# First attention with fp32 scores in 32-row tiles, masked before the product, and fp32 output projection and logits

## The chip, the core and the metric

The kernel runs on one core of a Trainium2 chip. The metric is the device time of one execution in microseconds, lower is better.

## What is computed

A batch of 2 sequences of 2048 tokens, 256 channels, goes through four layers with residual sums: causal linear attention, a mixture of eight experts, window attention, and the mixture again. The change touches the first one and the router logits computed at its end. Cut to what matters:

```python
q = feature_map(layernorm(x) @ wq)      # 16 heads of 16, elu(t) + 1
k = feature_map(layernorm(x) @ wk)
v = layernorm(x) @ wv
def step(carry, qkv):                   # over the tokens, in order
    S_kv = S_kv + einsum('bhd,bhe->bhde', kt, vt)
    z = z + kt
    num = einsum('bhd,bhde->bhe', qt, S_kv)
    den = einsum('bhd,bhd->bh', qt, z)[..., None] + EPS
    return (S_kv, z), num / den
x = x + outs @ wo
logits = layernorm(x) @ gate_w.T        # for the mixture that follows
```

## The kernel before, in words

`linear_attention` handles 32 tiles of 128 tokens. Inside a tile the recurrence becomes products: scores k·q of every head, masked by `causal`, times the values (`attend`, L723), plus the queries times the running `state` (L744), which is brought forward by L591. All engines run the same software pipeline, written out by hand: `looped` calls `slot(i, p)` for i from -2 to 33, and slot i holds, in a fixed order for each engine, steps of tiles i-2 to i+3. So every engine's queue is in program order, with semaphores between the engines. There are no planners; a step that waits holds up all that stands behind it on its engine.

On PE, slot i before: QKV product of tile i+1 (L206, fp16 high and low parts, six matmuls of 512 and six of 256 columns), state product of tile i (L744), transposes of `xn` (L703), scores groups 0 and 1 (L715), transposes of the attention output (L769), then `attend` groups and scores groups 2 and 3 in turn with the k·v product (L781), transposes of `o`, of `xn2` and of the queries (all L703), output projection (L206 on `wo`), sixteen fp16 transposes of `stack` for keys and queries (L825, L833), logits (L206 on `wg`). The scores are made exact enough by splitting: `stack` holds for each head the high part, high part, low part and zero (queries) and high, low, high, zero (keys) in fp16, so that a pair of heads lies on 128 partitions and one head on 64. The same splitting into high and low fp16 parts serves the output projection and the logits: ACT writes the high half (L661, L667) and DVE the low half by subtraction (L538, L572).

On DVE the slot holds the features (L509), four masks (L610) from two PSUM banks used in turn, the division (L521 to L525), splits (L530, L538, L547, L565, L567, L572), the k·v mask (L554), the residual sum `x1` (L579) with its statistics (L584, L596), the state update (L591) and both normalisations (L603, L498). On ACT it holds exponential and relu (L635, L636), `v` (L641), copies, and the three copies of transposed operands (L677, L681, L691). GpSimd computes the reciprocal standard deviations and, in some slots, prepares tables for later layers (`prepare_pool`). Before the first product, `w` and `w_o` are split (L624, L626, L615, L617).

## Time and profile before

| what | us |
|---|---|
| median of 3 runs (1103.48 to 1106.71) | 1104.36 |
| the profiled execution | 1105.89 |
| its span, first to last instruction | 1104.0 |
| mean granted TensorE clock, as a share of 2.4 GHz | 0.878 |
| first layer, from the start to its last logits copy | 391 |

The profile lists PE (matmul), PEld (weight load), DVE (VectorE), ACT (ScalarE), POOL (GpSimd) and SP (the queue of DMA issues). A matmul on fp32 operands leaves two records, so `x8` of L744 is four matmuls; a transpose leaves one. An idle time in brackets names what ended it. A timeline row may merge several instructions of one line: its length then runs from the first start to the last end.

### The profile page before, as it was taken

What the parts mean: (1) busy time and instruction counts of PE and PEld (TensorE: products, weight loads), DVE (VectorE), ACT (ScalarE), POOL (GpSimd) and SP (SyncE); (2) the same over time, 40 slices, a digit from 0 to 9 for tenths busy, and PEclk for the clock granted to TensorE, in tenths of its full rate; (3) what the DMA queues carried; (4) which work ended last, traced back from release to release, by engine and by line L of the source; (5) the groups of instructions that cost most, each with busy time, mean ns of one, the idle gap of its engine ahead of it and who ended that gap; (6) DMA issues with size and microseconds to landing.
All of it is one profiled execution on the core that took longest, in us unless ns stands there. A gap on an engine that the chain in (4) does not pass through costs nothing. (4 is left out here: it accounts for less than half of the span.)

```text
span 1104.0 us, 23270 instructions
## 1 busy us (share of the span) xinstructions
PE 791.3 (72%) x7494; PEld 540.3 (49%) x7494; DVE 681.0 (62%) x2570; ACT 440.7 (40%) x1071; POOL 440.8 (40%) x638
## 2 busy tenths in 40 slices
PE   3899999889999700299704899999999981029970
PEld 2565656556565500277502555555555550027750
DVE  3778787777878677721103777777777756772110
ACT  3454545545454410022103566666666651002210
POOL 1231112222111120277843555556555542026884
PEclk9999999989999955589865999999999995558986
DMA  8300000000000000045545121222222210003554
GB/s 284 113 31 20 29 19 30 21 21 30 21 29 20 30 15 0 16 88 81 80 47 183 60 75 59 73 72 75 75 71 73 70 53 15 1 25 76 81 81 47
DMA packets 63471, 63.17 MB, mean 57 GB/s; under 512 B 14483, under 2 KB 56854, under 8 KB 63382
## 3 DMA queue, kind: packets, MB, share of 16 engines
q1 hardware_dynamic: 51094, 45.01, 12.7%
q0 software_dynamic: 12288, 17.05, 9.5%
q8 instruction: 47, 0.77, 0.3%
q14 instruction: 42, 0.34, 0.1%
HBM read 33.98 MB, written 28.05 MB: 56 GB/s over the span
## 5 line engine op out<-in xcount | busy, mean ns | idle before, releaser
L465 POOL TENSOR_TENSOR la_veps<-la_mv,eps 128x1 f32<-128x1 f32 x32 | 8.1, 254 | 254.3 <-DVE la_mv L596 254.3
L610 DVE TENSOR_TENSOR la_sc<-bank,la_causal 128x512 f32<-128x512 f32 x128 | 84.8, 683 | 6.4 <-PE bank L715 6.2
L206 PE MATMUL bank<-la_w,la_xT 128*128 128x256 f16 (+1 forms) x384 | 69.9, 333 | 7.8 <-DVE la_xT L530 7.8
L1357 POOL TENSOR_TENSOR wa_vw<-wa_kw,wa_nw 128x640 f32<-128x640 f32 x32 | 40.8, 1276 | 64.8 <-DVE wa_nw L1470 64.8
L723 PE MATMUL bank<-la_sc,la_v 128*32 128x128 f32 x1024 | 55.2, 288 | 14.7 <-DVE la_sc L610 11.8
L1687 PE MATMUL bank<-ident,wa_xn 128*128 128x128 f32 x128 | 27.3, 296 | 51.0 <-ACT wa_xn L1604 31.3
L952 POOL DMA_INDIRECT ma_rows<-rows_a,index x32 | 34.7, 1085 | 65.8 <-DVE index L1185 56.6
L965 POOL DMA_INDIRECT out_dram<-mb_y,index x32 | 50.8, 1586 | 20.1 <-issue 9.0
L1350 POOL TENSOR_TENSOR wa_qkw<-wa_kw,wa_qk 128x640 f32<-128x640 f32 x32 | 49.3, 1540 | 21.7 <-DMA wa_kw<-knear 21.5
L965 POOL DMA_INDIRECT middle<-ma_y,index x32 | 50.8, 1587 | 17.3 <-issue 8.7
L952 POOL DMA_INDIRECT mb_rows<-rows_b,index x32 | 31.6, 987 | 65.2 <-DVE index L1185 55.7
L1206 DVE TENSOR_SCALAR ma_y<-bank,ma_rows 128x256 f32<-128x256 f32 x32 | 14.0, 480 | 67.9 <-DMA middle<-ma_y,index 34.9
L1206 DVE TENSOR_SCALAR mb_y<-bank,mb_rows 128x256 f32<-128x256 f32 x32 | 14.0, 480 | 67.4 <-PE bank L1060 36.8
L206 PEld LDWEIGHTS bank<-la_w,la_xT 128*128 128x128 f16 x384 | 35.8, 99 | 34.0 <-DVE la_wo L617 8.2
L206 PE MATMUL bank<-w,wa_xT 128*128 128x512 f16 x192 | 50.7, 403 | 1.0 <-DVE wa_xT L1437 0.9
L661 ACT ACTIVATE la_oT<-bank 128x256 f16<-128x256 f32 x32 | 12.3, 384 | 88.5 <-PE bank L703 88.5
L673 ACT ACTIVATE la_outT<-bank 128x512 f32<-128x512 f32 x32 | 19.1, 598 | 67.9 <-PE bank L723 67.9
L509 DVE SCALAR_TENSOR_TENSOR la_qk<-la_ex,la_relu 128x512 f32<-128x512 f32 x32 | 24.8, 776 | 30.4 <-ACT la_relu L636 30.4
L995 ACT ACTIVATE ma_xT<-bank 128x512 f32<-128x512 f32 x16 | 9.5, 593 | 84.9 <-PE bank L1038 84.9
L995 ACT ACTIVATE mb_xT<-bank 128x512 f32<-128x512 f32 x16 | 9.5, 594 | 82.5 <-PE bank L1038 82.5
L1687 PEld LDWEIGHTS bank<-ident,wa_xn 128*128 128x128 f32 x128 | 13.4, 146 | 57.4 <-issue 53.4
L1408 DVE TENSOR_REDUCE wa_mparts<-bank 128x3 f32<-128x384 f32 x64 | 33.8, 530 | 11.9 <-PE bank L1753 11.9
(365 smaller groups left out, 2506.2 us busy)
## 6 DMA issues: line engine op xcount, KB each, us to landing
wa_kw<-knear SPq DMA_DIRECT2D x32, 320.0 KB, 2.8
middle<-la_x SPq DMA_DIRECT2D x32, 128.0 KB, 1.7
rows_a<-la_xn SPq DMA_DIRECT2D x32, 128.0 KB, 1.7
out_dram<-wa_x SPq DMA_DIRECT2D x32, 128.0 KB, 2.2
rows_b<-wa_xn SPq DMA_DIRECT2D x32, 128.0 KB, 1.7
x_sb<-in_x_dram SPq DMA_DIRECT2D x7, 512.0 KB, 8.3
x_sb<-middle SPq DMA_DIRECT2D x7, 512.0 KB, 7.8
knear<-wa_qk SPq DMA_DIRECT2D x32, 80.0 KB, 1.6
```

What stands on the lines that cost most here:

```text
L206: last = pe.matmul(out, x[:, n, c, :], w[:, m, c, :], start=((n, m, c) == terms[0]), stop=((n, m, c) == terms[-1] and not after))
L509: dve.scalar_tensor_tensor(qk[:, q, :], ex[:, q, :], 1.0, relu[:, q, :], ALU.min, ALU.add).then_inc(feat_d, 1)
L610: dve.tensor_tensor(sc[:, g, :, :], SC[g % 2][:, :].rearrange("p (h t) -> p h t", t=P), causal[:, :].unsqueeze(1).broadcast_to([P, 4, P]), ...
L673: act.activation(outT[:, q, :, :], O[:, :].rearrange("p (g t) -> p g t", g=4), ACT.Copy).then_inc(outT_d, 1)
L723: last = pe.matmul(O[32 * j:32 * j + 32, g * P:(g + 1) * P], v1[:, q, 4 * g + j, :], sc[:, g, j, :], start=False, stop=True, skip_group_ch ...
L952: pool.indirect_dma_start(out=rowsb[:, u % RING, s, :], out_offset=None, in_=rows, in_offset=bass.IndirectOffsetOnAxis(ap=index[:, e, PART ...
L965: pool.indirect_dma_start(out=total, out_offset=bass.IndirectOffsetOnAxis(ap=index[:, e, PART * half + s:PART * half + s + 1], axis=0), in ...
L1206: last = dve.tensor_scalar(y[:, u % YRING, s, :], DB[:, s * D:(s + 1) * D], rowsb[:, u % RING, s, D + e:D + e + 1], None, ALU.mult)
L1350: pool.tensor_tensor(qkw[:, :, :], kw[:, r, :, :], qk[:, q, 0:NEAR_D].unsqueeze(1).broadcast_to([P, BACK, NEAR_D]), ALU.mult).then_inc(qkw ...
L1357: pool.tensor_tensor(vw[:, :, :].rearrange("p w (h d) -> p (w h) d", d=HD), kw[:, r, :, :].rearrange("p w (h d) -> p (w h) d", d=HD), nw[: ...
L1408: dve.reduce_max(mparts[:, 0, n:WIDE:2], (MA, MB)[n][:, 0:PAIRS * P].rearrange("p (h s) -> p h s", s=P), AX.X).then_inc(red_d, 1)
L1687: last = pe.transpose(bank[:, c * P:(c + 1) * P], src[:, c * P:(c + 1) * P], k.ident[:, :])
```

## The change

- The scores are fp32 products on 32 partitions, which hold two heads of 16. The queries are stored twice in `qP`, with one head of each pair zeroed by a scale of 0 or 1 per partition (`parity`); so one matmul of 256 columns gives the scores of two heads, and the masks come ahead of the product. Eight such matmuls make a tile's scores, into four banks, one for each group of 32 partitions. `stack`, `kS`, `qS`, their sixteen transposes, three splits and two wide copies go; queries and keys are transposed once, in fp32 (four transposes).
- Output projection and logits are fp32 products (two matmuls each); the high and low splits of `oT`, `x2T` and `w_o` go.
- Both normalisations move from DVE to ACT as an activation with scale and bias per partition; DVE computes the bias (`drop`, `drop2`).
- `attend` does all 16 matmuls together, behind all four masks. The order of the slot on PE, DVE and ACT is new, and the bank `T` takes turns in k·v product, output transposes, `o` transposes and output projection.

PE, an early slot before, its first half (QKV of tile i+1, then the state product and the scores of tile i, and the output transposes of tile i-1):

```order
L206 MATMUL bank<-la_w,la_xT 128x512 x6
L206 MATMUL bank<-la_w,la_xT 128x256 x6
L744 MATMUL bank<-la_qT,la_state 128x128 x4
L703 MATMUL bank<-ident,la_xn 128x128 x2
L715 MATMUL bank<-la_qS,la_kS 128x128 x8
L769 MATMUL bank<-ident,la_outT 128x128 x4
L723 MATMUL bank<-la_sc,la_v 32x128 x4
L715 MATMUL bank<-la_qS,la_kS 128x128 x4
L781 MATMUL bank<-la_v,la_qk 128x136 x2
```

Scores, masks and values of a tile alternate here, and the QKV product of the next tile comes first. PE, the same slot of the changed kernel (its own line numbers), all but its last row, the logits product L786:

```order
L705 MATMUL bank<-la_qP,la_kT 128x256 x8
L715 MATMUL bank<-la_v,la_qk 128x136 x2
L206 MATMUL bank<-la_w,la_xT 128x512 x6
L206 MATMUL bank<-la_w,la_xT 128x256 x6
L735 MATMUL bank<-la_qT,la_state 128x128 x4
L746 MATMUL bank<-ident,la_outT 128x128 x4
L686 MATMUL bank<-ident,la_xn 128x128 x2
L758 MATMUL bank<-ident,la_qk 128x128 x4
L686 MATMUL bank<-ident,la_o 128x128 x2
L693 MATMUL bank<-la_sc,la_v 32x128 x16
L686 MATMUL bank<-ident,la_xn 128x128 x2
L780 MATMUL bank<-la_wo,la_oT 128x256 x2
```

The scores and the k·v product now stand ahead of the QKV product, and the values product stands behind the transposes of the features and of `o`.

ACT, the same slot of the changed kernel, from the QKV product's results to the transposed operands; before, L653, L681 and L691 stood among these:

```order
L626 ACTIVATE la_ex<-bank 128x512
L627 ACTIVATE la_relu<-bank 128x512
L632 ACTIVATE la_v<-bank 128x16x16
L642 ACTIVATE la_xn<-la_x,la_drop,la_rstd 128x256
L649 ACTIVATE la_xT<-bank 128x256
L658 ACTIVATE la_qP<-bank,la_none,la_parity 128x2x128 x2
L659 ACTIVATE la_kT<-bank 128x256
L665 ACTIVATE la_oT<-bank 128x256
L669 ACTIVATE la_qT<-bank 128x256
L675 ACTIVATE la_x2T<-bank 128x256
```

The copy of `oT`, on which the output projection waits, stands behind the three copies of queries and keys.

The diff, cut to its core:

```diff
+        ROWS = 4
...
-        w_o16 = sb("wo16", [P, 2, C, D], fp16)
...
+        parity = sb("parity", [P, 2])
+        none = sb("none", [P, 1])
...
-        stack = sb("stack", [P, 2, 2, H, 4, HD], fp16)
-        qS = sb("qS", [P, 2, H // 2, P], fp16)
-        kS = sb("kS", [P, 2, H // 2, P], fp16)
...
+        kT = sb("kT", [P, 2, C, P])
+        qP = sb("qP", [P, 2, C, 2, P])
+        sc = sb("sc", [P, ROWS, 4, P])
...
-        oT = sb("oT", [P, 2, 2, C, P], fp16)
+        oT = sb("oT", [P, 2, C, P])
...
-        x2T = sb("x2T", [P, 2, 2, C, P], fp16)
...
         pre = Prepared(nc)
-        X, QK, V, TQ, TK, S0, S1, O = k.bank
-        SC = [S0, S1]
+        X, QK, T, O = k.bank[0:4]
+        SC = k.bank[4:8]
...
+                def masked_scores(t, r):
+                    dve.wait_ge(sc_p, t * ROWS + (r + 1))
+                    if later(t, 1):
+                        dve.wait_ge(out_p, t)
+                    dve.tensor_tensor(sc[:, r, :, :], SC[r][:, :].rearrange("p (h t) -> p h t", t=P),
+                                      causal[:, :].unsqueeze(1).broadcast_to([P, 4, P]), ALU.mult).then_inc(sc_d, 1)
...
+                        dve.tensor_scalar(drop[:, q, 0:1], mv[:, q, 0:1], rstd[:, q, 0:1], -1.0, ALU.mult, ALU.mult).then_inc(drop_d, 1)
+                    if active(i):
+                        masked_scores(i, 0)
...
-                        dve.tensor_scalar(xn2[:, q, :], x1[:, q, :], mv2[:, q, 0:1],
-                                          rstd2[:, q, 0:1], ALU.subtract, ALU.mult).then_inc(xn2_d, 1)
...
+                        dve.tensor_scalar(drop2[:, q, 0:1], mv2[:, q, 0:1], rstd2[:, q, 0:1], -1.0, ALU.mult, ALU.mult).then_inc(drop2_d, 1)
+                    if active(i):
+                        masked_scores(i, 2)
+                        masked_scores(i, 3)
...
-                        dve.wait_ge(oT_d, t + 1)
-                        dve.tensor_tensor(oT[:, q, 1, :, :], TQ[:, 0:D].rearrange("p (c t) -> p c t", c=C),
-                                          oT[:, q, 0, :, :], ALU.subtract).then_inc(olo_d, 1)
...
-                        qv = qk[:, q, :].rearrange("p (n h d) -> p n h d", n=2, h=H)
-                        dve.tensor_copy(stack[:, q, 0, :, 0:2, :],
-                                        qv[:, 0, :, :].unsqueeze(2).broadcast_to([P, H, 2, HD])).then_inc(hi_d, 1)
...
-                        dve.tensor_tensor(stack[:, q, 0, :, 2, :], qv[:, 0, :, :], stack[:, q, 0, :, 0, :],
-                                          ALU.subtract).then_inc(lo_d, 1)
-                        dve.tensor_tensor(stack[:, q, 1, :, 1, :], qv[:, 1, :, :], stack[:, q, 1, :, 0, :],
-                                          ALU.subtract).then_inc(lo_d, 1)
...
-                        dve.tensor_tensor(x2T[:, q, 1, :, :], X[:, 0:D].rearrange("p (c t) -> p c t", c=C),
-                                          x2T[:, q, 0, :, :], ALU.subtract).then_inc(x2lo_d, 1)
...
-                        dve.scalar_tensor_tensor(x1[:, q, :], TQ[:, 0:D], 1 / WS,
-                                                 k.x[:, bass.ds(t, 1), :].squeeze(1), ALU.mult, ALU.add).then_inc(x1_d, 1)
-                    t, q = i - 1, (p + 1) % 2
-                    if active(t):
+                        dve.tensor_tensor(x1[:, q, :], T[:, 0:D], k.x[:, bass.ds(t, 1), :].squeeze(1), ALU.add).then_inc(x1_d, 1)
...
-                dve.scalar_tensor_tensor(w_o16[:, 1, :, :], w_o[:, :, :], WS, w_o16[:, 0, :, :], ALU.mult,
-                                         ALU.subtract).then_inc(w_lo, 1)
...
                 act.wait_ge(w_loaded, 48)
                 act.activation(w16[:, 0, :, :], w[:, :, :], ACT.Copy, scale=WS).then_inc(w_hi, 1)
-                act.wait_ge(wo_loaded, 16)
-                act.activation(w_o16[:, 0, :, :], w_o[:, :, :], ACT.Copy, scale=WS).then_inc(w_hi, 1)
...
+                        act.activation(outT[:, q, :, :], O[:, :].rearrange("p (g t) -> p g t", g=4), ACT.Copy).then_inc(outT_d, 1)
...
+                        act.activation(xn[:, q, :], k.x[:, bass.ds(t, 1), :].squeeze(1), ACT.Identity, bias=drop[:, q, 0:1],
+                                       scale=rstd[:, q, 0:1]).then_inc(xn_d, 1)
...
+                    t, q = i - 2, p
+                    if active(t):
...
+                        act.activation(xn2[:, q, :], x1[:, q, :], ACT.Identity, bias=drop2[:, q, 0:1],
+                                       scale=rstd2[:, q, 0:1]).then_inc(xn2_d, 1)
...
-                        act.wait_ge(feat_d, t + 1)
...
-                        act.activation(stack[:, q, 1, :, 0:3:2, :],
-                                       qk[:, q, D:2 * D].rearrange("p (h d) -> p h d", h=H).unsqueeze(2).broadcast_to([P, H, 2, HD]),
-                                       ACT.Copy).then_inc(hi_d, 1)
+                        act.wait_ge(qkT_p, t + 1)
...
+                        queries = QK[:, 0:D].rearrange("p (c t) -> p c t", c=C)
+                        for b in range(2):
+                            act.activation(qP[:, q, :, b, :], queries, ACT.Identity, bias=none[:, :], scale=parity[:, b:b + 1])
+                        act.activation(kT[:, q, :, :], QK[:, D:2 * D].rearrange("p (c t) -> p c t", c=C), ACT.Copy).then_inc(pair_d, 1)
...
-                        act.activation(oT[:, q, 0, :, :], TQ[:, 0:D].rearrange("p (c t) -> p c t", c=C), ACT.Copy).then_inc(oT_d, 1)
+                        act.activation(oT[:, q, :, :], halves(T), ACT.Copy).then_inc(oT_d, 1)
...
+                        act.activation(qT[:, q, :, :], queries, ACT.Copy).then_inc(qT_d, 1)
...
-                        act.activation(outT[:, q, :, :], O[:, :].rearrange("p (g t) -> p g t", g=4), ACT.Copy).then_inc(outT_d, 1)
...
-                        act.activation(kS[:, q, :, :], TK[:, :].bitcast(fp16).rearrange("p (h t) -> p h t", t=P), ACT.Copy).then_inc(kS_d, 1)
...
-                        act.activation(k.logits[:, bass.ds(t, 1), :].squeeze(1), X[:, 0:E], ACT.Copy, scale=1 / WS).then_inc(lg_d, 1)
...
-                        act.activation(qS[:, q, :, :], TQ[:, :].bitcast(fp16).rearrange("p (h t) -> p h t", t=P), ACT.Copy).then_inc(qS_d, 1)
+                        act.activation(x2T[:, q, :, :], halves(X), ACT.Copy).then_inc(x2T_d, 1)
...
-                def scores(t, q, g):
...
-                    r = 64 * (g % 2)
-                    for j in range(4):
-                        h = head(g, j)
-                        last = pe.matmul(SC[g % 2][:, j * P:(j + 1) * P], kS[r:r + 64, q, h // 2, :],
-                                         qS[r:r + 64, q, h // 2, :], start=True, stop=True)
-                    last.then_inc(sc_p, 1)
...
-                def attend(t, q, g):
...
-                    pe.wait_ge(sc_d, t * 4 + (g + 1))
-                    for j in range(4):
-                        last = pe.matmul(O[32 * j:32 * j + 32, g * P:(g + 1) * P], v1[:, q, 4 * g + j, :],
-                                         sc[:, g, j, :], start=False, stop=True, skip_group_check=True)
+                def attend(t, q, rows_of):
+                    pe.wait_ge(sc_d, t * ROWS + (max(rows_of) + 1))
+                    for g in range(4):
+                        for r in rows_of:
+                            last = pe.matmul(O[32 * r:32 * r + 32, g * P:(g + 1) * P], v1[:, q, 4 * g + r, :],
+                                             sc[:, r, g, :], start=False, stop=True, skip_group_check=True)
                     return last

                 def slot(i, p):
+                    t, q = i, p
+                    if active(t):
+                        pe.wait_ge(pair_d, t + 1)
+                        if later(t, 1):
+                            pe.wait_ge(sc_d, t * ROWS)
+                        for c in range(C):
+                            for r in range(ROWS):
+                                last = pe.matmul(SC[r][:, c * 2 * P:(c + 1) * 2 * P], kT[32 * r:32 * r + 32, q, c, :],
+                                                 qP[32 * r:32 * r + 32, q, c, :, :].rearrange("p b t -> p (b t)"), start=True, stop=True)
+                                if c == C - 1:
+                                    last.then_inc(sc_p, 1)
...
+                        if later(t, 4):
+                            pe.wait_ge(lg_d, t - 3)
+                        split_product(pe, X[:, 0:D], xT[:, q, :, :, :], w16[:, :, :, 2 * D:3 * D]).then_inc(v_p, 1)
...
-                        transpose2(X, xn[:, q, :], xT_p)
-                    t, q = i, p
-                    if active(t):
-                        pe.wait_ge(qS_d, t + 1)
-                        pe.wait_ge(kS_d, t + 1)
-                        scores(t, q, 0)
-                        scores(t, q, 1)
...
-                    t, q = i, p
-                    if active(t):
-                        pe.wait_ge(v_d, t + 1)
-                        attend(t, q, 0)
-                        scores(t, q, 2)
...
+                    t, q = i + 2, p
+                    if active(t):
+                        pe.wait_ge(xn_d, t + 1)
+                        if later(t, 1):
+                            pe.wait_ge(v_d, t)
+                        transpose2(X, xn[:, q, :], xT_p)
+                    t, q = i + 1, (p + 1) % 2
+                    if active(t):
+                        pe.wait_ge(feat_d, t + 1)
+                        for n in range(2 * C):
+                            last = pe.transpose(QK[:, n * P:(n + 1) * P], qk[:, q, n * P:(n + 1) * P], k.ident[:, :])
+                        last.then_inc(qkT_p, 1)
...
-                        transpose2(TQ, o[:, q, :, :].rearrange("p h d -> p (h d)"), oT_p)
+                        transpose2(T, o[:, q, :, :].rearrange("p h d -> p (h d)"), oT_p)
+                    if active(i):
+                        attend(i, p, range(ROWS)).then_inc(out_p, 1)
...
-                        pe.wait_ge(olo_d, t + 1)
-                        split_product(pe, TQ[:, 0:D], oT[:, q, :, :, :], w_o16[:, :, :, :]).then_inc(y_p, 1)
...
-                        transpose2(V, qk[:, q, 0:D], qT_p)
...
-                        for h in range(H // 2):
-                            last = pe.transpose(TK[:, :].bitcast(fp16)[:, h * P:(h + 1) * P],
-                                                stack[:, q, 1, 2 * h:2 * h + 2, :, :].rearrange("p h n d -> p (h n d)"), k.ident16[:, :])
-                        last.then_inc(kS_p, 1)
...
-                        for h in range(H // 2):
-                            last = pe.transpose(TQ[:, :].bitcast(fp16)[:, h * P:(h + 1) * P],
-                                                stack[:, q, 0, 2 * h:2 * h + 2, :, :].rearrange("p h n d -> p (h n d)"), k.ident16[:, :])
-                        last.then_inc(qS_p, 1)
+                        pe.wait_ge(oT_d, t + 1)
+                        for c in range(C):
+                            last = pe.matmul(T[:, 0:D], oT[:, q, c, :], w_o[:, c, :], start=(c == 0), stop=(c == C - 1))
+                        last.then_inc(y_p, 1)
...
-                        pe.wait_ge(x2lo_d, t + 1)
-                        split_product(pe, X[:, 0:E], x2T[:, q, :, :, :], k.wg16[:, :, :, :], all_terms=True).then_inc(lg_p, 1)
+                        pe.wait_ge(x2T_d, t + 1)
+                        for c in range(C):
+                            last = pe.matmul(X[:, 0:E], x2T[:, q, c, :], k.wg[:, c, :], start=(c == 0), stop=(c == C - 1))
+                        last.then_inc(lg_p, 1)
...
-                pe.wait_ge(w_lo, 2)
-                looped(pe, slot, -1, LOOPS, 33, 4, 2)
+                pe.wait_ge(w_lo, 1)
+                pe.wait_ge(wo_loaded, 16)
```

## Rows read from the trace of the kernel before

**Rows 1.** Timeline of DVE: the state update L591 of tiles 0, 5, 6, 31.
```profile
32.68 0.50 DVE L591 SCALAR_TENSOR_TENSOR la_state<-la_state,la_keep,la_kv 128x272 f32<-128x272 f32 x1
...
88.87 0.50 DVE L591 SCALAR_TENSOR_TENSOR la_state<-la_state,la_keep,la_kv 128x272 f32<-128x272 f32 x1
...
99.94 0.50 DVE L591 SCALAR_TENSOR_TENSOR la_state<-la_state,la_keep,la_kv 128x272 f32<-128x272 f32 x1
...
380.50 0.50 DVE L591 SCALAR_TENSOR_TENSOR la_state<-la_state,la_keep,la_kv 128x272 f32<-128x272 f32 x1
```

**Rows 2.** Windows of 10 us: busy us of each engine, clock, DMA share, GB/s.
```profile
90.00:100.00 10.00, 9.06 (x105) 6.12 (x104) 7.86 (x21) 4.75 (x11) 1.18 (x3) 1.00 0.04 15
```

**Rows 3.** Timeline of PE in one slot (start, us, engine, line, count).
```profile
89.09 2.11 PE L206 MATMUL bank<-la_w,la_xT 128*128 128x512 f16 x12
...
91.04 1.06 PE L744 MATMUL bank<-la_qT,la_state 128*128 128x128 f32 x8
...
91.93 0.38 PE L703 MATMUL bank<-ident,la_xn 128*128 128x128 f32 x2
...
92.58 0.66 PE L769 MATMUL bank<-ident,la_outT 128*128 128x128 f32 x4
...
94.11 0.73 PE L781 MATMUL bank<-la_v,la_qk 128*128 128x136 f32 x4
...
94.77 0.43 PE L723 MATMUL bank<-la_sc,la_v 128*32 128x128 f32 x8
...
95.12 0.22 PEld L715 LDWEIGHTS bank<-la_qS,la_kS 64*128 64x128 f16 x4 [0.20 <-issue]
```

**Rows 4.** Timeline of ACT and DVE in the same slot.
```profile
90.58 0.60 ACT L635 ACTIVATE la_ex<-bank 128x512 f32<-128x512 f32 x1
...
91.08 0.59 ACT L636 ACTIVATE la_relu<-bank 128x512 f32<-128x512 f32 x1
...
91.70 0.69 DVE L509 SCALAR_TENSOR_TENSOR la_qk<-la_ex,la_relu 128x512 f32<-128x512 f32 x1 [0.67 <-ACT la_relu L636]
...
92.68 1.29 DVE L610 TENSOR_TENSOR la_sc<-bank,la_causal 128x512 f32<-128x512 f32 x2 [0.28 <-PE bank L715]
...
93.88 0.17 DVE L521 TENSOR_SCALAR la_den<-bank 128x16 f32<-128x16 f32 x1
...
94.37 0.42 DVE L525 TENSOR_TENSOR la_o<-bank,la_rden 128x256 f32<-128x256 f32 x1
...
99.02 0.42 DVE L579 SCALAR_TENSOR_TENSOR la_x<-bank,x_sb 128x256 f32<-128x256 f32 x1
...
99.15 0.38 ACT L677 ACTIVATE la_qT<-bank 128x256 f32<-128x256 f32 x1
...
99.49 1.02 ACT L681 ACTIVATE la_kS<-bank 128x1024 f16<-128x1024 f16 x1
```

**Rows 5.** Timeline of ACT and PE in the window-attention stage.
```profile
702.71 0.59 ACT L1596 ACTIVATE wa_xn<-wa_x,wa_drop,wa_rstd 128x256 f32<-128x256 f32 x1
...
703.20 0.59 ACT L1604 ACTIVATE wa_xn<-x_sb,wa_drop,wa_rstd 128x256 f32 x1
...
707.85 1.03 PE L1806 MATMUL bank<-w_p,wa_oT 128*128 128x256 f32 x4
...
710.62 0.61 PE L1832 MATMUL bank<-wg,wa_x2T 128*128 128x8 f32 x4
...
710.98 0.26 PEld L1692 LDWEIGHTS bank<-ident,wa_stack 128*128 128x128 f16 x3
```

**Rows 6.** Windows of 10 ns: L723 matmuls in flight (x) while eight records issue.
```profile
205.07:205.08 0.01, 0.01 (x4) 1.00 0.00 0
...
205.21:205.22 0.01, 0.01 (x8) 1.00 0.00 0
```

**Rows 7.** Timeline of DVE: one feature instruction beside a large GpSimd one.
```profile
237.55 2.48 DVE L509 SCALAR_TENSOR_TENSOR la_qk<-la_ex,la_relu 128x512 f32<-128x512 f32 x1 [1.06 <-ACT la_relu L636]
```

**Rows 8.** Timeline of the first QKV product: its weight load and what it waited for.
```profile
16.13 0.14 PEld L206 LDWEIGHTS bank<-la_w,la_xT 128*128 128x128 f16 x2 [8.22 <-DVE la_wo L617]
```

More of the change, by code:

```diff
@@ L423, in slot @@
                         sp.dma_start(x_base[bass.ds(t * P, P), :], x1[:, q, :]).then_inc(x1_s, 16)
[L424 to L426 removed]
+                looped(sp, slot, 1, LOOPS, TILES + 1, 4, 2)
                 sp.wait_ge(w_loaded, 48)
@@ new lines, in slot @@
+                    t, q = i, p
+                    if active(t):
+                        pe.wait_ge(v_d, t + 1)
+                        if later(t, 2):
+                            pe.wait_ge(x1_d, t - 1)
+                        for c in range(C):
+                            last = pe.matmul(T[:, c * E * (HD + 1):(c + 1) * E * (HD + 1)].rearrange("p (h n) -> p h n", h=E),
+                                             qk[:, q, D + c * P:D + (c + 1) * P],
+                                             v1[:, q, c * E:(c + 1) * E, 0:HD + 1], start=True, stop=True)
+                        last.then_inc(kv_p, 1)
```

308 lines of the change are left out of this document (124 added, 184 removed).

## The prediction

> **What bounds the kernel now.** The change touches only the first layer, so I began with how that layer is paced. The state update L591 runs once a tile, from 32.68 us for tile 0 to 380.50 us for tile 31: 347.8 us over 31 intervals, 11.22 us each on average, 11.07 us in an undisturbed pair [rows 1]. The windows show PE busy for 9.06 of 10 us at clock 1.00, the level of 2.4 GHz, DVE 7.86, ACT 4.75 [rows 2]. No engine is full: PE waits for masks and splits and is the nearest to full. The slot must therefore be walked through in the order of the queues, which is what I did for the new one. Later layers are the same code and simply start earlier.
>
> **Prices.** Four fp32 matmuls of 128 columns (L744) hold PE from 91.04 to 91.93 us, 0.22 us each [rows 3]; so one of 256 columns costs 0.445 us, two 0.89. The same product in the window layer agrees: two of 256 columns end after 1.03 us with their drain [rows 5]. The QKV product takes 1.95 us (89.09 to 91.04); the k·v product 0.66 with what follows it, of which 2 x 136 columns at this price are 0.47. Transposes: four in 0.66 us with a drain of about 0.28, so 0.125 each, 0.25 for two and 0.5 for four [rows 3]. `attend` of four matmuls of 128 columns leads to the next load after 0.35 us (94.77 to 95.12), where their price side by side would be 0.22: so a change of array layout costs 0.13 to 0.19 (the rest of the k·v row), and I take 0.15. Logits with four fp32 records free PE after 0.36 us [rows 5].
>
> The unknown is how the eight scores matmuls of 256 columns on 32 partitions run. One after another they cost 8 x 0.445 = 3.56 us, four side by side 0.89. No row has fp32 on 32 partitions. The nearest one is `attend`, which splits the array by columns into four: four records are in flight within 0.02 us and all eight 0.14 us later [rows 6], four at a time. I take 0.89, since the four row groups write four different banks, and keep 3.56 as the other end. The Trainium skill (TensorE: Matmul & The Clock Gate, Measured speedup vs the span model) gives 3.07 times for four row tiles instead of 4. By that the scores would take 3.56 / 3.07 = 1.16 us, 0.27 more a tile, and the forecast would be 9 us later; no run here shows it yet.
>
> **The walk of one slot,** from PE's start of the scores of tile i. PE: scores 0.89, layout 0.15, k·v 0.47, so QKV of tile i+1 at 1.51. State product at 3.46, output transposes of i-1 at 4.35, `xn` transposes at 4.85, feature transposes of i+1 at 5.10 if the features are there. They are: exponential starts 1.49 after QKV and relu 0.50 later, 0.59 long, features 0.62 after relu's start and 0.69 long [rows 3, 4]: 1.51 + 1.49 + 0.50 + 0.62 + 0.69 = 4.81. The feature transposes free PE at 5.60. The division starts when the output transposes have landed, 4.35 + 0.66 + 0.03 = 5.04, and takes 0.91 us to the end of L525 [rows 4], so `o` is ready at 5.95 and **PE waits 0.4 us** for it. From 6.0: `o` transposes 0.25, layout 0.15, values 16 x 0.22 / 4 = 0.89, layout 0.15, `xn2` transposes 0.25, so the output projection may start at 7.69. Its operand: feature transposes landed 5.10 + 0.66 = 5.76; ACT then does two copies with scale and bias by pointer, which follow each other by 0.49 us [rows 5], one plain copy 0.34, and `oT` 0.38 [rows 4]: 5.80 + 0.98 + 0.34 + 0.38 = 7.50. Just in time. Then projection 0.89, logits 0.36, layout 0.15: next slot at 9.1 us. Of it 8.7 us are PE's own work.
>
> DVE nearly ties. The projection lands 1.03 after 7.69, at 8.72; `x1` to the state update is 0.92 (99.02 to 99.94) [rows 1, 4], then state, statistics and `drop` about 0.6: the first mask starts about 10.3, 1.2 into the next slot, when the scores are out. Four masks at 0.6, the k·v mask 0.4 and `drop2` 0.1 put the features at 4.1, where relu ends. DVE's sum is about 7.4 us and ACT's 6.6, both with slack elsewhere. The normalisations that go to ACT (0.59 instead of 0.41 on DVE) lie in ACT's idle 2 us ahead of the exponential, at the slot's start; if that cover were gone they would push the exponential, hence the features, one for one. DVE loses five splits of 0.42 us and two normalisations. SP's DMAs keep their number (xn2 of i-2 is now issued ahead of x1 of i-1), GpSimd gains waits only on work done two tiles earlier.
>
> **The sum.** Before, 31 intervals at 11.1 us would be 344; the actual 347.8 hold some 4 us of disturbance (one L509 stretched to 2.48 us beside a large GpSimd instruction [rows 7]), which I keep. After: 31 x 9.1 + 4 = 286. Gain 62 us. Prologue: the first QKV waits for the split of `w_o` on DVE, at 16.13 us [rows 8]. That split and its copy on ACT go; but tile 0's normalisation and transposes now stand behind the split of `w`. Between nothing and 3 us, I take 2. The drain after tile 31 loses two subtractions and gets longer fp32 products: zero, between -1 and +1. So 1105.9 - 64 = 1042 against the profiled execution; the median of the runs is 1.5 us below that execution, hence **1040 us**.
>
> **Rivals.**
> 1. *Row groups do not overlap* (slower). If fp32 matmuls on different 32-partition groups run one after another, scores cost 3.56 instead of 0.89: +2.67 us in each slot, all on PE, which has no slack before the QKV product. 32 x 2.67 = 85 us, so 1125 us. The break-even is at 0.89 + 2.0 = 2.9 us per tile of scores. Against it: the column groups do overlap [rows 6]. For it: that is another split. 8%.
> 2. *Overlap by two only.* A matmul's second fp32 record must wait for its first, and if the queue starts in strict order this blocks the next group: each starts 0.22 after the last, 8 x 0.22 + 0.22 = 2.0 us, +1.1 a tile, 1075 us. Against: four records within 0.02 us in [rows 6]. The Trainium skill (same page, The mechanism) says that matmuls start and end strictly in program order; by that rule this rival would hold, and the trace here disagrees for column groups. 10%.
> 3. *A longer round trip.* PE's 0.4 us wait grows: the chain features, transposes, three copies, `oT`, projection, `x1`, state, masks has no slack over 0.2 us, and each hop can cost more than I took. At 9.6 us a slot the time is 1056. 15%.
> 4. *No wait at all,* 8.7 us a slot: 1028. 7%.
> The forecast itself has 60%, with 0.2 us a slot of error, 1033 to 1047. That the change would not do what it says is excluded by the order of the instructions.
>
> **How the numbers follow.** Range 1022 to 1070: it holds cases 3 and 4 and the forecast, and leaves out the serial case, most of case 2, and surprises. A measurement of this kernel tells 0.3% (3.3 us) from no change. Faster holds in all cases but the first: 0.9; slower 0.09; same 0.01.
>
> **What would show it.** The state update once per 9.1 us, at clock 1.00; eight score matmuls (sixteen records) issued within about 1.0 us; PE idle only ahead of the `o` transposes, about 0.4 us, released by DVE; `oT` done just before the projection; ACT's scaled copies 0.59 us long. Wrong if the scores take 2 us or more, if ACT ends the wait ahead of the scores or the projection, or if later layers change length.

## The result and the profile after

The changed kernel takes 1040.32 us (median of 4 runs, 1035.13 to 1040.60), the kernel before 1105.53 us (4 runs, 1103.48 to 1107.22) on the same chip; the ratio is 0.9399 with a 95% interval of 0.937 to 0.9429. The forecast was 1040. The profiled execution is the shortest of them, 1035.13 us with a span of 1033.2, 5 us below the median; the run "again" below gives a trace nearer to the median.

The state update, now L583, is the row to begin with, as in [rows 1]. Timeline of VectorE (DVE), tiles 0, 9, 10 and 31:

```profile
27.23 0.47 DVE L583 SCALAR_TENSOR_TENSOR la_state<-la_state,la_keep,la_kv 128x272 f32<-128x272 f32 x1
...
111.26 0.50 DVE L583 SCALAR_TENSOR_TENSOR la_state<-la_state,la_keep,la_kv 128x272 f32<-128x272 f32 x1
...
120.32 0.51 DVE L583 SCALAR_TENSOR_TENSOR la_state<-la_state,la_keep,la_kv 128x272 f32<-128x272 f32 x1
...
309.85 0.50 DVE L583 SCALAR_TENSOR_TENSOR la_state<-la_state,la_keep,la_kv 128x272 f32<-128x272 f32 x1
```

31 intervals take 282.6 us (309.85 - 27.23) where they took 347.8 [rows 1]: 9.12 us each, 9.06 where nothing disturbs. So 65.2 of the 70.8 us between the two spans are here; tile 0 comes 5.45 us sooner, and from the last state update to the next layer's first VectorE instruction it is 12.54 us instead of 11.99. From there to the end both traces agree within 1 us (710.8 and 711.5).

Not all of the 65.2 us is work that went. One interval of the trace before is 14.65 us long, its neighbours 11.16: the stretched feature instruction of [rows 7] makes TensorE wait 2.10 us for the masks behind it, and the granted clock of the 7 us that hold the end of this wait and what follows is 0.53, near the lower of its two levels (1.2 GHz). Timeline and window of before:

```profile
240.78 0.65 PE L723 MATMUL bank<-la_sc,la_v 128*32 128x128 f32 x8 [2.10 <-DVE la_sc L610]
```

```profile
240.00:247.00 7.00, 6.22 (x46) 3.82 (x47) 4.55 (x12) 1.40 (x3) 0.14 (x1) 0.53 0.00 0
```

The trace after has no such interval, and that is 3.5 us of the difference.

One slot on TensorE (PE), the counterpart of [rows 3]. In the brackets: idle time before the row, and what ended it.

```profile
110.36 1.15 PE L705 MATMUL bank<-la_qP,la_kT 32*128 32x256 f32 x16
...
111.44 0.73 PE L715 MATMUL bank<-la_v,la_qk 128*128 128x136 f32 x4
...
112.01 2.11 PE L206 MATMUL bank<-la_w,la_xT 128*128 128x512 f16 x12
...
113.96 1.06 PE L735 MATMUL bank<-la_qT,la_state 128*128 128x128 f32 x8
...
114.85 0.60 PE L746 MATMUL bank<-ident,la_outT 128*128 128x128 f32 x4
...
115.29 0.38 PE L686 MATMUL bank<-ident,la_xn 128*128 128x128 f32 x2
...
115.52 0.66 PE L758 MATMUL bank<-ident,la_qk 128*128 128x128 f32 x4
...
116.47 0.44 PE L686 MATMUL bank<-ident,la_o 128*128 128x128 f32 x2 [0.29 <-DVE la_o L544]
...
116.83 1.08 PE L693 MATMUL bank<-la_sc,la_v 128*32 128x128 f32 x32
...
118.12 1.03 PE L780 MATMUL bank<-la_wo,la_oT 128*128 128x256 f32 x4
```

Only one wait is left, that ahead of the `o` transposes, 0.26 to 0.45 us from slot to slot. From one start to the next the scores take 1.08 us (110.36 to 111.44), the QKV product 1.95, the state product 0.89. What VectorE and ScalarE do meanwhile, beside [rows 4]:

```profile
114.00 0.59 ACT L627 ACTIVATE la_relu<-bank 128x512 f32<-128x512 f32 x1
...
114.79 0.68 DVE L532 SCALAR_TENSOR_TENSOR la_qk<-la_ex,la_relu 128x512 f32<-128x512 f32 x1
...
115.49 0.17 DVE L538 TENSOR_SCALAR la_den<-bank 128x16 f32<-128x16 f32 x1
...
115.99 0.42 DVE L544 TENSOR_TENSOR la_o<-bank,la_rden 128x256 f32<-128x256 f32 x1
...
116.35 1.02 ACT L658 ACTIVATE la_qP<-bank,la_none,la_parity 128x256 f32<-128x256 f32 x2 [0.26 <-PE bank L758]
...
117.53 0.39 ACT L665 ACTIVATE la_oT<-bank 128x256 f32<-128x256 f32 x1
...
119.39 0.42 DVE L574 TENSOR_TENSOR la_x<-bank,x_sb 128x256 f32<-128x256 f32 x1 [2.10 <-PE bank L780]
```

The division (L538 to L544) starts as soon as the features (L532) are done, and also just as the output transposes (L746, 114.85 + 0.60) have landed: two causes within 0.05 us. Which of them holds it this view can't say; the experiments do.

Windows, of before and of after (busy us of PE, weight loads, DVE, ACT, POOL, then the granted clock, DMA share, GB/s). Before:

```profile
100.00:180.00 80.00, 73.29 (x823) 48.55 (x820) 64.25 (x167) 42.75 (x89) 12.41 (x34) 1.00 0.08 25
```

After:

```profile
100.00:180.00 80.00, 77.05 (x811) 59.98 (x810) 60.28 (x160) 51.74 (x125) 17.29 (x90) 1.00 0.09 30
```

At full clock (2.4 GHz) in both, TensorE's idle share fell from 8% to 4%. Per tile that is about 0.9 us of idle time before and 0.34 after; the rest of the 2.0 us a tile is TensorE's work that went.

### The profile page after: what moved, and what is told of

It is laid out like the page before. It is cut to its first block and busy times, and to the rows that moved or that the text cites. A ratio compares the mean times of both kernels' runs of the same rounds, so it can differ in the third digit from the quotient of the medians.

```text
span 1033.2 us, 21943 instructions
## 1 busy us (share of the span) xinstructions
PE 743.8 (72%) x6854; PEld 539.8 (52%) x6854; DVE 607.7 (59%) x2410; ACT 438.5 (42%) x1134; POOL 436.5 (42%) x638
## 5 line engine op out<-in xcount | busy, mean ns | idle before, releaser
L459 POOL TENSOR_TENSOR la_veps<-la_mv,eps 128x1 f32<-128x1 f32 x32 | 6.2, 195 | 151.7 <-DVE la_mv L566 151.7
L901 POOL DMA_INDIRECT mb_rows<-rows_b,index x32 | 34.8, 1086 | 65.5 <-DVE index L1134 56.3
L901 POOL DMA_INDIRECT ma_rows<-rows_a,index x32 | 31.8, 992 | 65.4 <-DVE index L1134 56.0
L574 DVE TENSOR_TENSOR la_x<-bank,x_sb 128x256 f32<-128x256 f32 x32 | 13.6, 425 | 68.9 <-PE bank L780 68.9
L206 PEld LDWEIGHTS bank<-la_w,la_xT 128*128 128x128 f16 x384 | 37.9, 99 | 27.4 <-issue 3.1
L469 POOL TENSOR_TENSOR la_veps<-la_mv,eps 128x1 f32<-128x1 f32 x32 | 6.1, 190 | 80.5 <-DVE la_mv L588 80.3
L1568 ACT ACTIVATE wa_qk<-bank 128x416 f32<-128x416 f32 x32 | 16.6, 517 | 55.4 <-PE bank L209 55.4
L686 PE MATMUL bank<-ident,la_xn 128*128 128x128 f32 x128 | 26.8, 292 | 16.0 <-ACT la_xn L619 12.7
```

Source lines behind the costliest of these rows:

```text
L206: last = pe.matmul(out, x[:, n, c, :], w[:, m, c, :], start=((n, m, c) == terms[0]), stop=((n, m, c) == terms[-1] and not after))
L686: last = pe.transpose(bank[:, c * P:(c + 1) * P], src[:, c * P:(c + 1) * P], k.ident[:, :])
L901: pool.indirect_dma_start(out=rowsb[:, u % RING, s, :], out_offset=None, in_=rows, in_offset=bass.IndirectOffsetOnAxis(ap=index[:, e, PART ...
```

## The experiments

All times have the kernel before beside them on the same chip, 1105.3 to 1106.6 us in its medians. A slot's length is read from one state update to the next, where nothing else disturbs it. The edits are shown cut to their core; `[...]` and words behind `#` stand for code that is left out.

### The changed kernel again

> The changed kernel itself once more, to have its times and a second trace beside the others of this chip. Theory: 9.06 us a slot, 1035 to 1041 us in every execution. The first trace was of an execution of 1035.1 us while four others took 1038.9 to 1040.6, with a mean clock of 0.878 against 0.872 to 0.875. Theory A: the slower ones hold one stretch at clock 0.50 after a stall of PE of about 2 us, as the kernel before had one at 238 to 248 us, and the new trace, if it is of 1038 us or more, shows it. Theory B: the later layers are longer by 5 us and the first one ends at 321 us all the same.

1039.8 us (1038.67 to 1040.97), ratio 0.9411 (0.9387 to 0.9435). Neither theory had the place of the 5 us. The slots in the middle are the same 9.06 us, at clock 1.00. But tile 0's state update is at 30.77 us instead of 27.23, and the last interval is 9.61 instead of 8.12 us. Timeline of ScalarE in the execution shown above, and then in this one:

```profile
8.44 1.48 ACT L599 ACTIVATE la_w<-la_w 128x1536 f16<-128x1536 f32 x1 [3.70 <-DMA la_w<-in_wv_dram]
```

```profile
10.36 1.48 ACT L599 ACTIVATE la_w<-la_w 128x1536 f16<-128x1536 f32 x1 [5.43 <-DMA la_w<-in_wv_dram]
```

The weights' transfer landed 1.9 us later. Most of the rest is the clock after all, in short stretches (windows of this run):

```profile
23.00:26.00 3.00, 2.87 (x21) 1.97 (x22) 0.96 (x3) 0.95 (x3) 0.24 (x1) 0.62 1.09 372
...
310.00:313.00 3.00, 3.00 (x37) 2.44 (x38) 0.00 (x0) 1.25 (x3) 0.00 (x0) 0.58 0.00 0
```

TensorE was granted little more than its lower level (1.2 GHz) twice: in the first slots, and behind the drain's wait for `o`, of 2.02 us in either trace. The wait in the execution shown above, with the window behind it, and then the wait in this one:

```profile
306.11 0.44 PE L686 MATMUL bank<-ident,la_o 128*128 128x128 f32 x2 [2.02 <-DVE la_o L544]
```

```profile
307.00:310.00 3.00, 2.64 (x36) 2.16 (x26) 1.01 (x3) 1.05 (x3) 0.00 (x0) 1.00 0.00 0
```

```profile
309.56 0.44 PE L686 MATMUL bank<-ident,la_o 128*128 128x128 f32 x2 [2.02 <-DVE la_o L544]
```

So the same idle time was followed by the low clock in one execution and not in the other.

This trace gives the change's sum nearer to the median: tile 0 -1.9 us, 31 intervals 284.0 instead of 347.8 (-63.8), the way to the next layer +0.8: -64.9. The later layers take 710.2 us in it instead of 711.5.

### Scores one after another

```diff
-  kT[32 * r:32 * r + 32, q, c, :],
+  kT[0:32, q, c, :],
-  qP[32 * r:32 * r + 32, q, c, :, :]
+  qP[0:32, q, c, :, :]
```

> All eight scores matmuls read partitions 0 to 31 instead of four different groups of 32, so that none can run beside another; the scores of three groups in four are those of the wrong heads, the work is otherwise the same. This builds the slower rival. If PE's program order sets the slot, the scores take 3.56 us instead of 0.89, the slot 9.06 + 2.67 = 11.7 us and the kernel 1038 + 85 = 1123 us, slower than before (1105). If the chain through DVE and ACT set the slot and PE had slack, less: 10.5 us a slot and about 1085.

1164.69 us (1162.78 to 1165.56), ratio 1.0537 (1.0505 to 1.0568): slower than the kernel before. Sixteen records on one row group, timeline of TensorE:

```profile
140.33 3.72 PE L705 MATMUL bank<-la_qP,la_kT 32*128 32x256 f32 x16
...
143.98 0.75 PE L715 MATMUL bank<-la_v,la_qk 128*128 128x136 f32 x4
144.55 3.79 PE L206 MATMUL bank<-la_w,la_xT 128*128 128x512 f16 x12
```

The scores take 3.65 us to the next start, 2.57 more than the 1.08 us of the four groups. Slots that nothing else disturbs are 11.63 us (116.29 to 127.92, say), 2.57 more than 9.06. But the mean is 13.05 (35.04 to 439.47 over 31 intervals), and the reason stands in the next row, the QKV product at 144.55, of the same size as always: 3.79 us instead of 2.11. The windows have the clock:

```profile
140.00:144.00 4.00, 4.00 (x22) 3.22 (x20) 2.35 (x6) 1.11 (x3) 0.74 (x2) 1.00 0.10 33
144.00:147.00 3.00, 3.00 (x11) 1.41 (x11) 2.15 (x5) 0.00 (x0) 0.00 (x0) 0.59 0.00 0
```

TensorE has work without a gap in both windows, in the first one nearly all of it on a quarter of the array's rows, and in the second the clock is 0.59, near the lower level. It does not fall in every slot: 12 of the 31 intervals are 11.35 to 11.82 us long, with the same scores. So serial scores cost 125 us against the changed kernel, 82 of them by the scores' length (32 x 2.57), the rest, some 43, in the slots with the low clock.

### Two row groups at a time

```diff
+  kT[32 * (r % 2):32 * (r % 2) + 32, q, c, :],
+  qP[32 * (r % 2):32 * (r % 2) + 32, q, c, :, :]
```

> The score products of the row groups 2 and 3 use the keys and queries of groups 0 and 1 (so eight of the sixteen heads get other scores), and only two 32-row groups of the array have work at a time. If the time of the scores goes by the number of groups side by side, they take 8 x 0.445 / 2 = 1.8 us instead of 1.07 us of issue, and the slot becomes 9.9 us with the clock at full speed: 25 us more, 1065 us. The open question from the run serial is the clock: if it falls whenever fewer than four groups work, stretches at half speed appear here as well and the time is over 1080 us; if it falls only as far as the work per time does, it stays up.

1067.36 us (two runs, 1066.53 and 1068.18), ratio 0.9655 (0.9634 to 0.9676). Timeline of TensorE, and a window:

```profile
121.80 2.00 PE L705 MATMUL bank<-la_qP,la_kT 32*128 32x256 f32 x16
123.73 0.73 PE L715 MATMUL bank<-la_v,la_qk 128*128 128x136 f32 x4
```

```profile
140.00:150.00 10.00, 9.64 (x99) 7.61 (x95) 6.94 (x18) 5.81 (x16) 1.57 (x5) 1.00 0.08 26
```

1.93 us of scores, slots of 9.91 us, clock 1.00. One group 3.65, two 1.93, four 1.08 us: the time goes by the number of groups at work (3.56, 1.78 and 0.89 at 0.445 a product), plus 0.1 to 0.2 us. In this run the clock is 1.00 from 32 to 330 us; in the run with one group it fell again and again. These two runs show that much, not why.

### The order in which the groups are issued

```diff
-  for c in range(C):
-      for r in range(ROWS):
+  for r in range(ROWS):
+      for c in range(C):
```

> The eight scores matmuls issued group by group (both halves of group 0, then of group 1, ...) instead of half by half. If the queue starts matmuls in strict program order, the second half of a group waits for the first and holds up the next group: about 5 x 0.445 = 2.2 us instead of 0.9, +1.3 us a slot, 1080 us. If matmuls of a free group are pulled ahead, no change within 3 us (1035 to 1042).

1038.96 us (1036.70 to 1040.09), ratio 0.9404 (0.9377 to 0.9432), slots of 9.07 to 9.08 us. L705 takes 1.17 us:

```profile
111.75 1.17 PE L705 MATMUL bank<-la_qP,la_kT 32*128 32x256 f32 x16
```

Within 0.05 us of the first start four products are in flight (window of 20 ns, L705 alone), although the second product of group 0 stands ahead of those of the other groups in the program:

```profile
111.78:111.80 0.02, 0.02 (x4) 1.00 0.00 0
```

A group's second product right behind its first costs 0.02 us. So a product that must wait for its own rows does not hold back the other groups noticeably.

### The values product ahead of the `o` transposes

```diff
+  if active(i):
+      attend(i, p, range(ROWS)).then_inc(out_p, 1)
   t, q = i - 1, (p + 1) % 2
   if active(t):
       pe.wait_ge(o_d, t + 1)
       transpose2(T, o[...], oT_p)
-  if active(i):
-      attend(i, p, range(ROWS)).then_inc(out_p, 1)
```

> The 16 values matmuls of tile i ahead of the transposes of o of tile i-1, so that PE has work in its wait for o. If that wait is what makes the slot 9.06 and not 8.7 us: 8.75 us a slot, 10 us less, 1028. If ACT's chain (three copies, then oT) sets the start of the output projection as well, the wait only moves to the projection: oT lands at about 7.6 us of the slot instead of 7.5, 9.0 to 9.2 us a slot, 1036 to 1042.

1037.20 us (1035.60 to 1039.09), ratio 0.9387 (0.9362 to 0.9412), slots of 9.00 to 9.07 us. The wait for `o` is gone and stands ahead of the projection:

```profile
111.22 1.13 PE L780 MATMUL bank<-la_wo,la_oT 128*128 128x256 f32 x4 [0.26 <-ACT la_oT L665]
```

With `o` transposed later, its copy on ScalarE comes too late for the projection instead. A second, shorter wait stands ahead of the feature transposes, for VectorE's features:

```profile
108.71 0.66 PE L758 MATMUL bank<-ident,la_qk 128*128 128x128 f32 x4 [0.16 <-DVE la_qk L532]
```

The wait has only moved, and the interval of the ratio overlaps that of the changed kernel.

### Logits into the gap, in two places

Both kernels compute the logits of tile i-3 instead of i-2 in a slot, in a score bank, so that TensorE has 0.4 us of work with nothing to wait for. "fill" puts it between the `xn2` transposes and the projection of the order just shown; "fill_o" between the feature and the `o` transposes of the changed kernel's order. ScalarE's copy of the logits moves with them, behind that of `oT`.

```diff
-  t, q = i - 2, p                      # behind the projection
+  t, q = i - 3, (p + 1) % 2            # in the gap
   if active(t):
       pe.wait_ge(x2T_d, t + 1)
       for c in range(C):
-          last = pe.matmul(X[:, 0:E], x2T[:, q, c, :], k.wg[:, c, :], ...)
+          last = pe.matmul(SC[3][:, 0:E], x2T[:, q, c, :], k.wg[:, c, :], ...)
```

> The values product stands ahead of the o transposes as in the run attend_first, and the logits of tile i-3 (one slot later than in the changed kernel) stand between the xn2 transposes and the output projection, in a score bank that the masks have left. My theory says that the slot of 9.07 us is 8.7 us of TensorE's own work and one wait of 0.3 to 0.5 us on the chain o, its transposes, oT; the logits then cover that wait: slots of 8.7 to 8.8 us, some 10 us less over 31 slots, 1026 to 1032 us. The rival says that the round through VectorE (x1, state, masks, features, division) is the true bound at about 9.05 us: then the wait comes back ahead of the scores or the o transposes and the time stays at 1036 to 1041 us.

> The same logits of tile i-3 stand between the feature transposes and the o transposes, with the values product behind them as in the changed kernel. If only the wait ahead of the o transposes bounds, slots of 8.75 us and 1028 us. But here o, its transposes, the values product, the projection and x1 follow each other: 6.1 us on VectorE from x1 to o and 2.8 us on TensorE from o to the end of the projection are 8.9 us, so by my theory this one gets slots of 8.9 us, some 5 us less than the changed kernel and slower than fill by 4 to 6 us: 1031 to 1036 us. If the order of the two makes no difference, the round is not what bounds.

fill: 1036.89 us (1035.12 to 1039.47), ratio 0.9373 (0.9352 to 0.9395). fill_o: 1036.93 us (1035.57 to 1038.84), ratio 0.938 (0.9361 to 0.9399). The number of my theory fell for fill, and the rival's holds: its slots are 8.96 to 9.07 us. In fill_o they are 8.84 to 9.02; it was expected at 1031 to 1036 us and slower than fill, and is neither. In both the wait sits ahead of the feature transposes now. Timeline of TensorE and VectorE in fill:

```profile
117.89 0.66 PE L760 MATMUL bank<-ident,la_qk 128*128 128x128 f32 x4 [0.19 <-DVE la_qk L532]
118.47 1.08 PE L693 MATMUL bank<-la_sc,la_v 128*32 128x128 f32 x32
...
120.40 1.13 PE L788 MATMUL bank<-la_wo,la_oT 128*128 128x256 f32 x4
```

```profile
112.70 0.42 DVE L574 TENSOR_TENSOR la_x<-bank,x_sb 128x256 f32<-128x256 f32 x1 [2.13 <-PE bank L788]
...
117.15 0.69 DVE L532 SCALAR_TENSOR_TENSOR la_qk<-la_ex,la_relu 128x512 f32<-128x512 f32 x1
...
121.77 0.42 DVE L574 TENSOR_TENSOR la_x<-bank,x_sb 128x256 f32<-128x256 f32 x1 [2.23 <-PE bank L788]
```

This closes a round of 9.07 us: 5.19 from `x1` to the end of the features on VectorE without a pause (112.70 to 117.89), 3.88 from there through TensorE's queue to the projection and the next `x1`. VectorE idles 2.2 us in it and nevertheless lies on the round that sets the slot. For fill this is read from the rows; the next experiment tests it, in fill_o.

### Eight columns of statistics

```diff
-  dve.bn_stats(stats2[:, q, 0:6], x1[:, q, :])
+  dve.bn_stats(stats2[:, q, 0:6], x1[:, q, 0:8])
```

> The changed kernel, but the statistics of the second normalisation are taken over 8 of the 256 columns, so that this one VectorE instruction of 0.43 us is about 0.2 us shorter; the normalised rows and the logits are then others, and the later stages may differ with them, so it is read by the first layer's slots alone. My theory now: the slot of 9.06 us is the round x1, statistics, state, masks, features, division on VectorE (6.4 us in a row without idle time), then o transposes, values, xn2 transposes and projection on TensorE. Then each slot gets shorter by what the instruction does, 0.2 to 0.25 us, to 8.8 to 8.9 us, and the wait ahead of the o transposes shrinks by as much. The rival: that wait has another last link (the output transposes of TensorE, or ScalarE's copies). Then the slots stay at 9.06 us and VectorE idles 0.2 us more ahead of x1.

> The same 8 columns of statistics in fill_o, whose slots are 8.84 us where undisturbed and 9.01 to 9.07 us elsewhere, with TensorE waiting 0.2 us for the features. My theory: that wait goes, and TensorE's own work alone is left, 8.65 us a slot. The rival, that fill_o's slot is TensorE's own work already: no change, 8.84 us.

With other statistics the later layers get other logits (they take 713.0 us in this trace, 710.2 in that of again), so these two are read by their slots. In the changed kernel (short, 1037.48 us, ratio 0.9384 (0.9366 to 0.9401)) my theory fell: the slots stay at 9.06 us although the instruction is 0.25 us shorter. Timeline of VectorE and TensorE, a slot on:

```profile
114.68 0.68 DVE L532 SCALAR_TENSOR_TENSOR la_qk<-la_ex,la_relu 128x512 f32<-128x512 f32 x1
...
115.53 0.17 DVE L538 TENSOR_SCALAR la_den<-bank 128x16 f32<-128x16 f32 x1 [0.17 <-PE bank L746]
...
116.51 0.44 PE L686 MATMUL bank<-ident,la_o 128*128 128x128 f32 x2 [0.36 <-DVE la_o L544]
```

The division now waits for TensorE's output transposes. So the changed kernel's 0.4 us is TensorE's own way out and back: output transposes, division, `o` transposes, with too little other work between. VectorE's round only ties with it. In fill_o, where the logits lie in that gap, the same edit (short_fill) gives slots of 8.71 to 8.75 us, where 8.65 was expected, and 1028.54 us, ratio 0.9306 (0.9291 to 0.9322): there VectorE's round was the bound.

### What two parts of the change are worth

"norm_dve" takes both normalisations back to VectorE:

```diff
-  dve.tensor_scalar(drop[...], mv[...], rstd[...], -1.0, ALU.mult, ALU.mult)
+  dve.tensor_scalar(xn[:, q, :], k.x[...], mv[...], rstd[...], ALU.subtract, ALU.mult)
-  act.activation(xn[:, q, :], k.x[...], ACT.Identity, bias=drop[...], scale=rstd[...])
```

(the same for `xn2`), and "split_out" the two products to fp16 halves:

```diff
-  pe.matmul(T[:, 0:D], oT[:, q, c, :], w_o[:, c, :], ...)
+  dve.tensor_tensor(oT[:, q, 1, :, :], halves(T), oT[:, q, 0, :, :], ALU.subtract)
+  split_product(pe, T[:, 0:D], oT[:, q, :, :, :], w_o16[:, :, :, :])
```

(the same for `x2T` and the logits; the split of `w_o` ahead of the first tile comes back too).

> Both normalisations go back to VectorE (0.42 us each in place of the 0.21 us of drop and drop2), and ScalarE loses its two activations of 0.60 us. My theory has VectorE's chain from x1 to the features nearly tied with the rest (late by 0 to 0.1 us): two times 0.2 to 0.3 us more ahead of the features then lengthen the slot by 0.3 to 0.5 us, to 9.4 to 9.6, and the kernel to 1050 to 1056 us. The rival, that ScalarE's chain of copies sets the slot and VectorE has slack, gives no change or a gain, 1035 to 1041 us.

> The output projection and the logits go back to fp16 halves (two subtractions of 0.42 us a tile on VectorE, 0.64 instead of 0.89 us of projection on TensorE), all else as changed. My theory: the projection saves 0.25 us but its operand comes 0.45 us later, and the logits wait for their second half until about 8.65 us into the slot: slots of 9.2 to 9.4 us and 1 to 2 us more ahead of the first tile, 1044 to 1052 us. So the part of the change on these two products would be worth 5 to 12 us of the 65. The rival, that VectorE's load is what the change relieved and each subtraction counts in full, gives +0.85 us a slot, 1066 us.

norm_dve: 1049.31 us (1048.51 to 1050.92), ratio 0.9484 (0.9461 to 0.9506), slots of 9.24 to 9.42 us: 0.2 to 0.4 a slot more, a little less than was expected. split_out: 1047.62 us (1044.92 to 1049.42), ratio 0.9474 (0.945 to 0.9497), slots of 9.0 to 9.2 us, where 9.2 to 9.4 were expected, and the first QKV product at 17.53 us. Against again these two parts are worth 9.5 and 7.8 us of the 65 by the medians, 8.1 and 7.0 by the ratios.

For norm_dve the slots bear this out: its 31 intervals take 293.9 us instead of 284.0. For split_out they do so only in part: its intervals take 285.6 us, 1.5 us go to the first QKV product, and some 4 us of its trace lie in the later layers (714.9 us instead of 710.2), which the edit does not touch. The rest of the gain, some 50 us, lies with the scores, their operands and the new order of the slot; how it divides among these stays open.

### Both drops on GpSimd

The kernel fill_o, with the negated product of mean and reciprocal deviation made by GpSimd behind the latter, for both normalisations:

```diff
-  dve.tensor_scalar(drop[:, q, 0:1], mv[:, q, 0:1], rstd[:, q, 0:1], -1.0, ...)
+  pool.tensor_tensor(drop[:, q, 1:2], mv[:, q, 0:1], rstd[:, q, 0:1], ALU.mult)
+  pool.tensor_tensor(drop[:, q, 0:1], none[:, :], drop[:, q, 1:2], ALU.subtract)
```

> fill_o, with both drop values (mean times reciprocal deviation, negated) computed by GpSimd right behind the reciprocal deviation instead of by VectorE ahead of the masks: two instructions of 0.2 us fewer in each of VectorE's rounds (0.1 us each by their spacing), two more of 0.2 us on GpSimd each, which has over 2 us to spare. My theory: fill_o's slot is VectorE's round, so it falls by 0.1 to 0.2 us from 8.84 and 9.01 us to 8.71 to 8.85 us, as in short_fill, and the kernel to 1028 to 1032 us with the whole computation done. The rival: GpSimd's result comes late for ScalarE's normalisations or its longer chain holds VectorE's statistics, and the time stays at 1035 to 1039 us.

**1026.96 us** (1024.46 to 1030.37), ratio 0.9303 (0.9276 to 0.9329), with the whole computation done: 1.2% less than the changed kernel's 1039.8, whose interval of the ratio it does not touch, and a little below the 1028 to 1032 expected. The slots are 8.71 to 8.77 us, and TensorE has no idle time left in the middle:

```profile
100.00:180.00 80.00, 79.88 (x854) 60.70 (x852) 59.67 (x149) 51.11 (x129) 27.56 (x133) 1.00 0.10 32
```

## Why the prediction held, step by step

- **The slot, 9.1 us.** Measured 9.06. In order, predicted and measured from the scores' start (110.36): QKV 1.51 and 1.65, state product 3.46 and 3.60, output transposes 4.35 and 4.49, feature transposes 5.10 and 5.16, `o` transposes 6.0 and 6.11, projection 7.69 and 7.76. No start on TensorE is off by more than 0.15 us; on VectorE one is (below).
- **The scores, 0.89 us side by side.** With the change of layout 1.04 was predicted and 1.08 measured; the runs serial and pairs show that this hangs on four groups at work, 3.65 us against 1.08, 3.4 times. The Trainium skill (TensorE: Matmul & The Clock Gate, Measured speedup vs the span model) measured 3.07 times for four row tiles with 512 columns. That would make 1.19 us of serial's 3.65, an estimate; the measurement decides, and the 9 us that it would have added to the forecast did not come.
- **The wait of 0.4 us for `o`.** It is there, mostly 0.29 and up to 0.45 us, and it is what the prediction said: output transposes, then division. The run short shows it, whose slots stay at 9.06 us with a shorter VectorE round. That next to nothing comes of filling this wait alone was the experiments' to find: attend_first moves it to the projection, since ScalarE's chain ties, as "just in time" had it.
- **VectorE nearly ties.** It does, and more closely than the walk had it. `x1` was predicted at 8.72, where the projection's row ends; it starts at 9.03 (119.39 less 110.36), 0.24 us behind the end of that row. The features were predicted to end at 4.81, 0.3 us ahead of their transposes; they end at 5.11 (114.79 + 0.68), and the transposes start at 5.16. This slack was the step that the walk had wrong. It cost nothing here, as TensorE was not ready sooner, but with 0.3 us of slack norm_dve would hardly have cost its 0.2 to 0.4 us at once, and fill would have gained more. VectorE's 7.4 and ScalarE's 6.6 us of work a slot are 6.8 and 5.9 by the window above.
- **The sum.** The intervals were predicted at 286 us, with 4 us of disturbance kept. They measured 282.6 and 284.0: the term of disturbance was mis-sized, 2 to 3 us instead of 4 (282.6 or 284.0 less 31 x 9.06 = 280.9). What was kept as disturbance was for the most part the one interval of 14.65 us with the low clock, and neither trace after has one like it, though GpSimd's large instruction is there still (2.13 us at 199.70).
- **The prologue, -2 us.** The first QKV product starts at 14.42 us in the one trace after and at 16.34 in the other; before it was 16.16. That is mostly when the weights landed. Timeline of ScalarE before, and of TensorE in the two traces after:

```profile
8.70 1.48 ACT L624 ACTIVATE la_w<-la_w 128x1536 f16<-128x1536 f32 x1 [3.98 <-DMA la_w<-in_wv_dram]
```

```profile
14.42 4.00 PE L206 MATMUL bank<-la_w,la_xT 128*128 128x512 f16 x12 [1.09 <-DVE la_xT L563]
```

```profile
16.34 4.00 PE L206 MATMUL bank<-la_w,la_xT 128*128 128x512 f16 x12 [1.09 <-DVE la_xT L563]
```

From the start of the weights' first half (8.70, 8.44 and 10.36) to the first QKV product it is 7.46 us before and 5.98 in both traces after; split_out, which takes the split of `w_o` back, has 7.47. So this split was worth 1.5 us, and the term of 2 was near. But from the same point to tile 0's state update it is 24.0 us before and 18.8 and 20.4 after, 3.6 to 5.2 less: the first tile's own shorter way was left out of the term. The drain, predicted at zero, costs 0.6 to 0.8.

- **The number.** 1040 against 1040.32 is closer than the terms are. The intervals gave 2 to 3 us more than forecast and the first tile's way 1.6 to 3.2, while the drain, and in again weights that landed 1.7 us later than before, took some of it back; single executions lie 5 us apart. A slot of 9.06 us was foreseen, the agreement within 0.3 us is luck.
- **Rival 1, serial scores.** Its condition doesn't hold. Its price was too low: 1125 us by length alone, 1165 measured, since the clock's part, some 43 us, was missing from it.
- **Rival 2, overlap by two.** 1075 us was its price, and the direct trial of two groups at a time gives 1067. Its mechanism, that strict order blocks the next group, is what by_row tested, where it should have shown most: 0.02 us. By the Trainium skill (same page, The mechanism) matmuls start and end strictly in program order, which would have made the scores longer there; with 1.17 us and four products in flight at once, this run speaks against that for products on different row groups.
- **Rivals 3 and 4.** 9.6 us a slot did not come. 8.7 us without a wait is what pool_drop reaches, 1027 us, where rival 4 had 1028: the estimate of TensorE's own work, 8.7 us, was right, but the changed kernel isn't there.

## What to carry to other kernels

Small matmuls on different 32-row groups of the array run side by side in fp32 too, and are worth an arrangement of the operands for it: one, two and four groups took 3.65, 1.93 and 1.08 us. Walk one slot through every queue and look for the second-last wait as well: here the logits' move alone brought the slot from 9.06 us to between 8.84 and 9.02, with a median within the spread of the runs; 0.25 us off VectorE's round alone left it at 9.06; and both together made 8.71 to 8.77 and 11 to 13 us of median (short_fill, pool_drop). An engine with 2 us of idle time in a slot can still be its bound, if the idle time lies behind the wait that closes the round.

## What the runs showed of the hardware that was not expected

- TensorE's granted clock fell to 0.59 behind 3.7 us in which it was never idle, but worked on 32 of its 128 rows, in many slots of serial and not in all; in pairs, on 64 rows, it stayed at 1.00. It made a cost of 82 us into one of 125. Why it fell is not shown.
- The same kernel: the same 2.02 us of idle time in the first layer's drain was followed by clock 1.00 in one execution and 0.58 in another. With a weight transfer that lands 1.9 us later and a low clock in the first slots, this is where the 5 us between these two traces came from.
